# Expert blocks of a Perceiver layer written out and woven into the last two tiles, with row biases and a third table stage

**Profiler page.** How to read it: one execution, slowest core, us unless ns; L and a number is a source line. 1 busy time by engine, 2 the same in 40 slices (tenths; PEclk the granted TensorE clock), 3 DMA queues, 4 the chain that set the end, 5 groups by cost and what they waited for, 6 DMA issues and landing times.

```text
span 538.8 us, 12464 instructions
## 1 busy us (share of the span) xinstructions
PE 478.7 (89%) x3656; PEld 328.3 (61%) x3657; DVE 287.8 (53%) x1085; ACT 212.2 (39%) x635; POOL 188.5 (35%) x290
## 2 busy tenths in 40 slices
PE   1979999999999999999999974788879999999991
PEld 1657676676675776776776743535535656566661
DVE  4544544667667658567676677445642333333331
ACT  0136555555454555545545540122512333333330
POOL 4041023354254243334343532243241333333332
PEclk9979999999999999999999995579878999999998
DMA  8401813113205014111100008011121222222221
GB/s 265 147 22 40 274 40 126 52 32 118 69 29 163 22 49 146 37 31 29 49 29 0 10 10 234 12 35 29 35 31 30 39 39 39 39 39 39 39 29 20
DMA packets 33574, 33.91 MB, mean 63 GB/s; under 512 B 7192, under 2 KB 28704, under 8 KB 33552
## 3 DMA queue, kind: packets, MB, share of 16 engines
q1 hardware_dynamic: 28624, 27.59, 17.1%
q0 software_dynamic: 4928, 6.05, 7.0%
HBM read 27.72 MB, written 6.00 MB: 63 GB/s over the span
## 4 chain that ended last, share of the span: by engine, by line
PE 66%; issue 10%; DVE 9%; DMA 6%; POOL 6%; ACT 1%; POOLq 1%; DVEq 0%; ACTq 0%; SPq 0%
PE bank L756 11%; PE bank L651 10%; PE bank L663 8%; PE bank L680 6%; PE bank L744 6%; PE bank L695 4%; DMA work<-expert_x,get_i 3%; PE bank L856 3%; PE bank L772 2%; PE bank L713 2%; PE bank L874 2%; DVE attT_bd L1296 2%; POOL slots L573 1%; PE bank L796 1%; PE bank L846 1%
## 5 line engine op out<-in xcount | busy, mean ns | idle before, releaser
L756 PE MATMUL bank<-arena,work 128*128 x184 | 91.0, 641 | 4.5 <-issue 3.4
L1140 DVE CUSTOM_DVE_ANT_0 work<-bank,mask_add 128x257 f32<-128x257 f32 x128 | 49.6, 424 | 72.3 <-PE bank L680 71.7
L1025 ACT ACTIVATE work<-work,s_min 128x257 f32<-128x257 f32 x128 | 64.2, 504 | 37.1 <-DVE s_min L1140 37.1
L502 POOL DMA_INDIRECT out<-work,add_i x23 | 36.4, 1584 | 91.2 <-DVE work L1229 77.5
L651 PE MATMUL bank<-arena,wk 128*128 128x256 f32 x256 | 65.5, 400 | 0.0
L756 PEld LDWEIGHTS bank<-arena,work 128*128 128x128 f32 x184 | 35.7, 204 | 44.9 <-issue 44.6
L663 PE MATMUL bank<-wv,arena 128*128 128x256 f32 x256 | 61.3, 383 | 0.0
L680 PE MATMUL bank<-arena 32*64 32x257 f32 x512 | 47.5, 404 | 7.2 <-ACT arena L1005 2.9
L651 PEld LDWEIGHTS bank<-arena,wk 128*128 128x128 f32 x256 | 47.1, 194 | 10.8 <-issue 3.6
L663 PEld LDWEIGHTS bank<-wv,arena 128*128 128x128 f32 x256 | 49.4, 193 | 7.0
L744 PE MATMUL bank<-arena,work 128*128 x184 | 43.8, 381 | 3.0 <-DVE work L1245 3.0
(11 more groups left out here) (209 smaller groups left out, 755.4 us busy)
## 6 DMA issues: line engine op xcount, KB each, us to landing
arena<-in_ctxT SPq DMA_DIRECT2D x32, 256.0 KB, 2.8
arena<-in_gate_w SPq DMA_DIRECT2D x8, 512.0 KB, 4.4
arena<-in_up_w SPq DMA_DIRECT2D x8, 512.0 KB, 5.8
arena<-in_down_w SPq DMA_DIRECT2D x8, 512.0 KB, 8.0
x_all<-in_x SPq DMA_DIRECT2D x1, 1024.0 KB, 5.5
expert_x<-xn SPq DMA_DIRECT2D x8, 128.0 KB, 1.7
out<-y SPq DMA_DIRECT2D x8, 128.0 KB, 1.7
expert_x<-zeros SPq DMA_DIRECT2D x3, 128.0 KB, 2.7
```

The lines of the kernel that those rows point to most:

```text
L502: g.indirect_dma_start(out=out, out_offset=bass.IndirectOffsetOnAxis(ap=add_i[:, 0:1], axis=0), in_=y_rows, in_offset=None, compute_op=ALU ...
L756: ins = mm(bk[:, :], xgT[:, c, :], arena[:, bass.ds(w + (k * DC + c) * F, F)], start=(c == 0), stop=(c == DC - 1))
L1025: a.activation(p_exp[i][:, g, :], s_m[g][:, :], ACT.Exp, bias=s_min[:, g:g + 1], scale=-1.0, accum_out=p_sum[i][:, g:g + 1]).then_inc(exp_ ...
L1140: w.tensor_tensor_reduce(out=s_m[g][:, :], in0=bank[2 + g % 2][:, 0:K], in1=mask_add[:, :], scale=1.0, scalar=BIG, op0=ALU.add, op1=ALU.mi ...
```

**Starting point.**

| | before |
|---|---|
| time, median of 3 | 540.79 us |
| profiled execution: its own time | 540.7 us |
| its span | 538.8 us |
| PE busy | 478.7 us (89%) |
| DVE busy | 287.8 us (53%) |
| ACT busy | 212.2 us (39%) |
| POOL busy | 188.5 us (35%) |
| mean granted TensorE clock | 0.945 |
| copy of 128x512 on VectorE (L1234), mean | 691 ns |
| add to `out`, indirect DMA on POOL (L502), mean | 1584 ns |
| bytes moved by DMA | 33.91 MB |

**Computes.**

```python
x = x + xattn(layernorm(x), ctx, ctx, mask, ...)     # per batch: K, V projections of 257 rows
x = x + diff_attn(layernorm(x), ...)                 # two softmaxes, RMS norm over all heads
# experts, on xf = layernorm(x) as 1024 rows
probs = softmax(xf @ router_w.T); topv, topi = top_k(probs, 2)
probs = probs * mask(topi); probs = probs / (probs.sum(-1) + 1e-9)
g = einsum('nd,edf->nef', xf, gate_w) + gate_b       # 256 -> 512
u = einsum('nd,edf->nef', xf, up_w) + up_b
h = silu(g) * u
y = einsum('ne,ned->nd', probs, einsum('nef,efd->ned', h, down_w) + down_b)
x = x + y
```

**Change tried.** Blocks are no longer a loop: all 23 are written out, and iterations T and T+1 too, as one order of steps for each engine. A block keeps its rows: VectorE adds the bias of gate and up in row layout from a row that SyncE broadcasts to 128 partitions (4 KB for each partition, 512 KB a block, from a small tensor in DRAM built early), ScalarE takes silu of 512 columns at once, VectorE multiplies, and only the product is turned. The gathered rows and the result rows have two buffers. Gathers and adds read their offsets straight from `ids`, without copies on VectorE. Tables are made in three stages (blocks 0 to 4, 5 and 6, 7 to 22). Only one expert, and no longer two, is loaded late, in three parts.

```diff
-NA = -(-(TOPK * P * TA - E * (P - 1)) // P)
-assert NA == 5
+NSTAGE = [-(-(TOPK * P * t - E * (P - 1)) // P) for t in (TA, TA + 1)] + [NB]
+assert NSTAGE == [5, 7, 23]
-LATE = 2
+LATE = 1
...
 # SyncE
+            def load_bias(n):
+                if n >= 2:
+                    sp.wait_ge(up_ready, n - 1)
+                e = sp.value_load(table[0:1, 0, n:n + 1], min_val=0, max_val=E - 1)
+                row = bias_d.rearrange("(e f) n -> e (f n)", f=FT)[bass.ds(e, 1), :]
+                sp.dma_start(q_flat[:, (n % 2) * 2 * F:(n % 2 + 1) * 2 * F], row.squeeze(0).partition_broadcast(P)
+                             ).then_inc(bias_in[n % 2], 16)
...
 # GpSimd
             def add(n):
-                pool.wait_ge(add_ready, n + 1)
+                pool.wait_ge(y_ready, n + 1)
+                if n >= 1:
+                    pool.wait_ge(rows_added, 16 * n)
...
+            close_att(T + 1)
+            add(0)
+            close_slots(T, last_slots_stored)
+            gather(4)
+            close_rms(T + 1)
+            close_rstd(T + 1)
+            add(1)
+            add(2)
+            close_slots(T + 1, last_slots_stored)
+            pool.wait_ge(last_xn2_stored, 16)
+            gather(5)
+            add(3)
+            gather(6)
...
+            for n in range(6, NB):
+                if n + 3 < NB:
+                    gather(n + 3)
+                add(n)
...
 # TensorE
+            block_gate(0, w)
+            close_route(T)
+            attend_qk(T)
+            block_up(0, w)
+            attend_v(T)
+            block_rows(1)
+            block_turn(0)
+            attend_scores(T)
+            close_rank(T)
+            w_last, w = w, block_weights(1)
+            block_gate(1, w)
+            block_up(1, w)
+            block_down(0, w_last)
+            block_rows(2)
+            block_turn(1)
+            close_seed(T)
...
+            for n in range(5, NB):
+                w_last, w = w, block_weights(n)
+                block_gate(n, w)
+                block_up(n, w)
+                block_down(n - 1, w_last)
+                if n + 1 < NB:
+                    block_rows(n + 1)
+                block_turn(n)          # 4 transposes of h_rows; before: 4 of gate, 4 of up
+            block_down(NB - 1, w)
...
 # ScalarE, a block
+            for n in range(4, NB):
+                block_silu(n)          # a.activation(silu, g_rows, ACT.Silu), 128x512
+                if n + 1 < NB:
+                    block_rows(n + 1)
+                block_turned(n)        # a.copy(hT, bank[3])
...
 # VectorE, a block
+            def block_gate(n):
+                ...
+                w.tensor_tensor(g_rows.rearrange("p (f k) -> p f k", f=FT),
+                                bank[0][:, :].rearrange("p (f k) -> p f k", f=FT), bias_b[n % 2][:, 0, :, :], ALU.add
+                                ).then_inc(gate_ready, 1)
+            def block_hidden(n):
+                ...
+                w.tensor_tensor(h_rows, u_rows, silu, ALU.mult).then_inc(h_ready, 1)
...
+            for n in range(6, NB):
+                block_gate(n)
+                block_up(n)
+                block_hidden(n)
+                block_weigh(n - 1)
```

More of the change, by code:

```diff
@@ L393, in _ @@
+            body(1)
+            for e in (0, 1):
+                for part in range(3):
+                    load_expert(e, part, experts_in)
+            sp.wait_ge(bias_turned, 1)
+            for k in range(BT):
+                sp.dma_start(bias_d.rearrange("r (n k i) -> r n k i", n=2, k=BT)[:, :, k, :],
+                             biasT[k * S:(k + 1) * S, :, :]).then_inc(bias_stored, 16)
             body(2)
-            load_expert(2, experts_in)
-            with sp.Fori(3, 6) as s:
+            for part in range(3):
+                load_expert(2, part, experts_in)
@@ L396, in _ @@
+            with sp.Fori(3, 7) as s:
                 body(s)
[L397 to L407, removed]
@@ L410, in _ @@
-            sp.wait_ge(o_ps, B)
-            for e in range(E - LATE, E):
-                load_expert(e, late_in)
+                for part in range(3):
+                    load_expert(s, part, experts_in)
+            body(7)
+            sp.wait_ge(v_ps, B - 2)
+            load_expert(E - 1, 0, late_in)
+            store_xn2(TA - 1, xn2_stored)
+            sp.wait_ge(v_ps, B)
+            load_expert(E - 1, 1, late_in)
+            sp.wait_ge(s_ps, 4 * (B - 1))
+            load_expert(E - 1, 2, late_in)
@@ new lines, in _ @@
+            load_bias(1)
+            load_ids(2)
+            store_xn2(TA, last_xn2_stored)
+            load_ids(3)
+            load_bias(2)
+            load_ids(4)
+            load_bias(3)
+            load_bias(4)
+            store_xn2(TA + 1, last_xn2_stored)
+            store_y0(TA, last_y0_stored)
+            sp.wait_ge(last_slots_stored, 16 * TOPK)
+            sp.wait_ge(table_ready, 2)
+            for n in range(NSTAGE[0], NSTAGE[1]):
+                load_ids(n)
+                load_bias(n)
@@ L421, in _ @@
+            sp.wait_ge(last_slots_stored, 16 * TOPK * 2)
+            sp.wait_ge(table_ready, 3)
+            for n in range(NSTAGE[1], NB):
+                load_ids(n)
+                if n == NSTAGE[1]:
+                    store_y0(TA + 1, last_y0_stored)
+                load_bias(n)
             sp.wait_ge(rows_added, 16 * NB)
@@ new lines, in close_rstd, with close_slots @@
+            def close_rstd(t):
+                pool.wait_ge(var2_ready, t - 1)
+                settle(pool)
+                step(g.tensor_scalar(rstd2[:, :], mv2[:, 1:2], LN_EPS, None, ALU.add))
+                g.tensor_tensor(rstd2[:, :], rstd2[:, :], neg_half[:, 0:1], ALU.pow).then_inc(rstd2_ready, 1)
+            def close_slots(t, signal):
+                pool.wait_ge(slots_ready, t - 1)
+                settle(pool)
+                for r in range(TOPK):
+                    g.indirect_dma_start(
+                        out=slots, out_offset=bass.IndirectOffsetOnAxis(ap=slot_u[:, r:r + 1], axis=0),
+                        in_=entry_i[:, r, :], in_offset=None).then_inc(signal, 16)
@@ new lines, in attend_rstd, with attend_queries @@
+            def attend_rstd(t):
+                pool.wait_ge(var1_ready, t)
+                settle(pool)
+                step(g.tensor_scalar(rstd[:, :], mv[:, 1:2], LN_EPS, None, ALU.add))
+                g.tensor_tensor(rstd[:, :], rstd[:, :], neg_half[:, 0:1], ALU.pow).then_inc(rstd1_ready, 1)
+            def attend_queries(t, chunks):
+                pool.wait_ge(qk1_evac, t)
+                q4 = qk1[:, 0, :, :].rearrange("p c (b q) -> p c b q", b=BT)
+                for c in range(chunks):
+                    ins = g.tensor_tensor(
+                        q1_bd[:, c, :, :, :],
+                        q4[:, c, :, :].unsqueeze(2).to_broadcast([P, BT, HH, S]),
+                        head_mask[:, :].unsqueeze(1).unsqueeze(3).to_broadcast([P, BT, HH, S]), ALU.mult)
+                ins.then_inc(q1_bd_ready, 1)
@@ L517, in body @@
                 if close:
[L519 to L527, removed]
+                    close_att(t)
                 if cross:
@@ L548, in body @@
                 if attend:
[L549 to L556, removed]
+                    attend_queries(t, DC)
                 if cross:
@@ L560, in body @@
                 if close:
[L561 to L570, removed]
-                    settle(pool)
-                    for r in range(TOPK):
-                        g.indirect_dma_start(
-                            out=slots, out_offset=bass.IndirectOffsetOnAxis(ap=slot_u[:, r:r + 1], axis=0),
-                            in_=entry_i[:, r, :], in_offset=None
-                            ).then_inc(last_slots_stored if before_last or last else slots_stored, 16)
@@ L577, in body @@
-                    if before_last:
-                        gather(1)
-                    if last:
-                        add(2)
+                    close_slots(t, slots_stored)
             pool.wait_ge(empty_in, 16)
             tile_loop(pool, step, POOL_STEPS, body)
-            pool.wait_ge(last_xn2_stored, 16 * (T - TA))
-            pool.wait_ge(last_y0_stored, 16 * (T - TA))
-            with pool.Fori(NA, NB) as n:
-                gather(n)
-                add(n - 2)
-            add(NB - 2)
@@ L592, in _ @@
-            add(NB - 1)
+            spread_batch(T - 1, BT - 1)
+            close_att(T)
+            pool.wait_ge(pads_in, 32 * (1 + T - TA))
+            pool.wait_ge(xn2_stored, 16 * TA)
+            gather(0)
+            close_rms(T)
+            attend_rstd(T)
+            close_rstd(T)
+            gather(1)
+            pool.wait_ge(y0_stored, 16 * TA)
+            gather(2)
+            attend_queries(T, 1)
+            gather(3)
+            close_att(T + 1)
+            add(0)
+            close_slots(T, last_slots_stored)
@@ new lines, in _ @@
+            gather(4)
[8 more added lines that the diff above has]
+            gather(6)
```

(191 more changed lines are left out.)

670 lines of the change are left out of this document (339 added, 331 removed).

**Effect.** Faster: a run takes 3.0% less time than it did.

The kernel after takes 524.15 us, the median of 4 runs (523.21 to 524.92), against 540.34 us before in the same comparison: a ratio of 0.9698, 95% interval 0.9676 to 0.9721. The profiled execution has a span of 522.1 us, 16.7 us shorter than before.

A forecast was written before the change was run, and what follows sets the result against it. From about 318 us the last two tiles' chains, then TensorE in the expert blocks, were taken as the bound. 540.8 less 7.5 (blocks) and 13 (chains) gave 520.3, plus 1.7 for handovers: 522 us, range 511 to 535.

The forecast's parts named there:

- the chains of the last two tiles: From about 318 us, where TensorE mostly waits: blocks 0 to 4 fill the waits, bringing block 6 13 us earlier.
- the steady blocks: 17 blocks from gate and up at 418.69 us, bound by TensorE: half the transposes go, saving 7.5 us.
- handovers: Waits at the new handovers between engines, 1.7 us added to the sum of 520.3 us.
- The change removes half of the transposes, 0.44 us a block, and a block takes 5.83 us: Steady blocks: only the product is turned, so TensorE saves 0.44 us and a block goes from 6.27 to 5.83 us.
- VectorE gets three operations of 512 columns, two of them behind up, about 1.5 us, and TensorE stays the bound: Steady blocks: down and the next rows, 1.96 us, cover VectorE's two operations behind up, about 1.5 us with handovers.
- A steady block takes 6.27 us before: TensorE in a steady block before: rows 0.22, eight transposes 0.87, gate and up 3.44, down 1.74, together 6.27 us.
- Blocks 0 to 4 move into the waits, and block 6 begins 13 us earlier, at 405.5 us: Last two tiles' chains: blocks 0 to 4 fill TensorE's waits and keep its clock up; block 6 at 405.5, not 418.69.
- the gate of block 5, forecast warm: In the chains, called block 4's in the forecast: gate and up, 6.33 us before against 3.44, should be warm.
- Two more function table loads in the chain: Last tiles' chains: two more ScalarE table loads would stand between the chain's steps, with no size of their own given.
- The bias loads stretch the adds to one in 7.2 us, and the kernel takes 545 us: Strongest way to slower: 512 KB broadcasts stretch adds, 17 blocks end 23 us late; slower by over 0.5% had chance 0.07.

**Why the prediction was right, and where its steps missed.**

The forecast was 522 us, the measurement 524.15 us. The direction and the size came out, by steps of which several missed. Forecast were 13 us for the chains of the last two tiles and 7.5 us for the steady blocks, less 1.7 us for handovers, 18.8 us in all. The trace has 7.4 us at the start of block 7 and 9.3 us from there to the end, 16.7 us. One part was 5.6 us too large and the other 1.8 us too small, so that the sum came within about 2 us is in part luck.

**The main cause.** The time fell by 16.2 us, and the span of the profiled execution by 16.7 us. In the trace block 7 began at 411.3 us in place of 418.7, the 15 blocks from it to block 22 took 92.9 us in place of 100.9, and the end was 1.2 us shorter. The largest single cause that was isolated is the loop over blocks 5 to 22 in the kernel before: with nothing but the loops written out that kernel took 534.9 us, 5.5 us less and a third of the whole gain. With the loop the starts of gate lay 7.1 and 6.35 us apart in turn; written out, a block without a wait took 6.3 us.

In its profiled run, the fastest of its four, the written-out kernel took 97.3 us for the 15 blocks, 3.7 us less than with the loop. Of the 4.4 us from there to 92.9, the halved transposes are 0.9 (a block of the kernel after took 6.25 us with its four transposes done twice, 6.19 as it is). Another 2.0 us are waits of TensorE for two gathers in the written-out kernel, of which the kernel after has none, where rows and results have two buffers and gathers are issued earlier; that these ended the waits was read from the traces and not tried alone. The cause of the remaining 1.5 us, some 0.1 us a block, stays open. The shorter end is mostly one wait ahead of the last block's down, 2.4 us for VectorE before and 0.8 us for ScalarE after.

The earlier block 7 has several causes, whose shares are not settled. With the first five blocks kept whole and not woven in, the kernel after took 531.7 us and block 7 began 7.5 us later; with two expert tables in place of three, so that blocks 5 and 6 wait for the last tile's slots too, it took 530.1 us and block 7 began 6.7 us later. Each is needed in the kernel after, and the two prices do not add up, since either takes block 7 back to about 418 us. But the old order with its loops written out reached block 7 at 413.95 us in its profiled run, only 2.7 us behind the kernel after. It was helped there by the clock: gate and up of block 5 took 3.7 us at a granted clock of 1.00, and 6.3 us at 0.56 with the loop.

**"The change removes half of the transposes, 0.44 us a block, and a block takes 5.83 us": the step that failed.** A block took 6.19 us. Doing the four transposes twice cost only 2 us in the whole kernel (526.14 us) and 0.06 us a block. Eight transposes had covered two things that must happen before the next gate, and four do not. One is ScalarE's copy of the turned rows, which ended at 497.82 us where gate's first weights came at 497.95. The other is TensorE's own reading of the next weight offset, 0.30 us and 0.15 us of arithmetic, which starts only when the wait of the transposes for VectorE's product is over. The gap was 0.37 us. With the rows turned before down it fell by 0.13 us (6.06 us a block), and with the offset also read before down it went: 5.82 us a block and 518.15 us. The profile put the gap down to "issue", since it saw no semaphore behind it. The Trainium skill, DMA: Bandwidth & Descriptors, section Latency and other measured facts, gives about 600 ns as the floor of a `tensor_load`. The traces show less for the read itself, 0.30 us, and 0.9 us from its start to gate's first weights (503.2 to 504.1 us).

**"VectorE gets three operations of 512 columns, two of them behind up, about 1.5 us, and TensorE stays the bound": right.** The two took 1.4 us, and the product ended at 496.92 us where the transposes that need it began at 497.25, so about 0.3 us were to spare. From block 7 to the gate of block 22 TensorE waited for no other engine's result that the profile shows.

**"A steady block takes 6.27 us before": also missed, the other way.** The sum was taken from one block, and it was one of the fast ones. The starts of gate and up lie 6.35 and 7.1 us apart in turn, 6.73 us on average. So the forecast saving of 0.44 us a block stood beside a measured 0.54, though both block lengths were wrong: the two errors nearly cancelled, and that is luck.

**"Blocks 0 to 4 move into the waits, and block 6 begins 13 us earlier, at 405.5 us": right in kind, too large.** The wait was filled: TensorE was busy for 13.54 us of the stretch from 345 to 360 us, before 10.21, at a clock of 0.98 and not 0.61. But block 7 came only 7.4 us earlier. A miscount is behind most of this: the gates that the prediction called those of blocks 4 and 6, at 402.59 and 418.69 us, were those of blocks 5 and 7. Block 6 had begun at 411.58 us and now began at 405.11, so the absolute 405.5 us was met and the gain was 6.5 us. Two things kept the gain small. The filled waits did not stay warm: from 360 to 375 us the granted clock was 0.77 where it had been 1.00, and of the 12.1 us by which block 0 was early block 3 kept 2.5. And there was a new wait of 5.8 us for the gather of block 5, so that the gate of block 5, forecast warm, took 2.96 us at a granted clock of 0.59. The ids of that gather had landed by 381.3 us, but GpSimd had the add of block 2 and the last slots to do first, and the add waited for VectorE, which had the gates of the last tile's routing ahead of the rows of block 2. With only that gather moved ahead the kernel took 517.1 us.

**"Two more function table loads in the chain": right, and weaving paid for them.** There were five after the tile loop and three before, 1.28 us each. The Trainium skill, ScalarE: Activation LUTs, section What ACT_TABLE_LOAD costs, gives 1283 ns for the load and about 1380 ns of drain for each switch. The trace agrees with the first, and shows no drain of that size: the copy before ended at 382.91 us, the load ran from 382.94 to 384.22, and the exponential began at 384.23.

**"The bias loads stretch the adds to one in 7.2 us, and the kernel takes 545 us": this way to the other side did not happen.** The bias broadcasts doubled the DMA share (0.25 to 0.51 from 420 to 480 us), but an add still landed in 3.8 us and a gather in 2.8 us, as before, and an add followed with every block of 6.19 us.

**What to carry to other kernels.**

Before counting on work taken off the bounding engine, list what the work was covering: the next step's inputs and the engine's own register reads must be ready in what is left. Take a block's length from the starts of many blocks, not from the pieces of one, and try a short loop written out before redesigning its body: here that alone was a third of the gain. Check which block a row of the profile belongs to before building a forecast on its start. Where small steps are woven together, the order on the engine that issues the gathers (here GpSimd, which also adds) decides when the next block can begin.

**What the runs showed of the hardware.**

- A register read that feeds an address, placed behind four transposes that wait for a semaphore, cost TensorE 0.24 us a block (6.06 us against 5.82 with the read one step earlier). It cost nothing that showed where eight transposes ran beside it (6.25 us a block, the sum of its matmuls) or the matmuls of down (5.82 us).
- Under the bias broadcasts the small loads on the same queue slowed: ids landed in 2.8 us where they had taken 1.7. Gathers and adds on the other queue kept their median times, 2.8 and 3.8 us, though in the crowded stretch around 391 us one gather took 5.14 us.
- The first matmuls behind a gap look slow in the profile. Gate took 1.98 us where its first weights came late, behind four transposes, and 1.72 us behind eight transposes or with rows and offset ready early. So the gap of 0.37 us a block stands as 0.11 us of "issue" and 0.26 us of gate.
